# Output projection: four split buffers, chunks taken in pairs during the feed-forward's first steps, and another order of sends, loads and reciprocals

## The edit

- `out_aT_hi` and `out_aT_lo` have four buffers each instead of two. ScalarE rounds three chunks ahead of the product instead of one, VectorE computes the rest two chunks ahead.
- Six chunks instead of ten run ahead of the feed-forward's first step; the other ten are taken in pairs ahead of each of its next five steps (-5 to -1), instead of six taken singly ahead of steps -5 to 0.
- The sends of attention's last half and of the group before the last move out of attention's block to the front of the projection's SyncE stream (`o_sb` is allocated for the whole kernel for that).
- VectorE takes the last group's reciprocal ahead of the first chunk's sum instead of behind the second's; on SyncE the steps that follow on it are interleaved otherwise with the loads of chunks 4 to 15.

```diff
@@ -409,10 +409,10 @@
             return {"sync": sync, "tensor": tensor, "scalar": scalar, "vector": vector, "gpsimd": gpsimd}
 
         out_sem = {n: sem(f"out_{n}") for n in "aT_hi aT_lo proj resid".split()}
-        A_RING = 4
+        A_RING, AHEAD = 4, 6
         OUT_CHUNKS = ROWS // CHUNK
-        OUT_FIRST = 10
-        OUT_PARTS = OUT_CHUNKS - OUT_FIRST + 3
+        OUT_FIRST = 6
+        OUT_PARTS = 9
         a_loaded = [sem(f"a_loaded{i}") for i in range(A_RING)]
 
         def out_done(eng, name, c):
@@ -429,68 +429,89 @@
 
             s = out_sem
             CT = CHUNK // P
-            aT = [sb(ctx, f"out_aT_{part}", [P, 2, KD, CHUNK], F32R) for part in ("hi", "lo")]
+            aT = [sb(ctx, f"out_aT_{part}", [P, A_RING, KD, CHUNK], F32R) for part in ("hi", "lo")]
             proj_ps = (gu_ps[:, 0:2, :], hT_ps[:, :, :])
-            load_sums, send_inverse, spread_inverse, load_group, load_inverse, send_out = last_group["sync"]
+            send_last_half, send_out_before, load_sums, send_inverse, spread_inverse, load_group, load_inverse, send_out = \
+                last_group["sync"]
 
             def chunks(part):
 
                 if part == 0:
-                    return range(-1, OUT_FIRST)
-                return (OUT_FIRST - 1 + part,)
+                    return range(OUT_FIRST)
+                first = OUT_FIRST + 2 * (part - 1)
+                return range(min(first, OUT_CHUNKS), min(first + 2, OUT_CHUNKS))
 
             def sync(sp):
-                then = {A_RING: send_inverse, A_RING + 1: spread_inverse, A_RING + 2: load_group,
-                        A_RING + 3: load_inverse, A_RING + 5: send_out}
+                send_last_half(sp)
+                send_out_before(sp)
                 load_sums(sp)
-                for c in range(A_RING, OUT_CHUNKS):
+                for c in range(4, 8):
+                    load_out(sp, c)
+                send_inverse(sp)
+                spread_inverse(sp)
+                load_out(sp, 8)
+                load_group(sp)
+                load_inverse(sp)
+                load_out(sp, 9)
+                send_out(sp)
+                for c in range(10, OUT_CHUNKS):
                     if c == SEQ // CHUNK * (BATCH - 1):
                         sp.wait_ge(ao_stored, 32 * BATCH * GROUPS)
                     load_out(sp, c)
-                    if c in then:
-                        then[c](sp)
 
             def tensor(pe, part):
                 for c in chunks(part):
-                    if 0 <= c < OUT_CHUNKS:
-                        out_done(pe, "resid", c - 2)
-                        out_done(pe, "aT_lo", c)
-                        for t in range(CT):
-                            for k in range(KD):
-                                for n, (x, w) in enumerate(passes(aT, woT)):
-                                    last = T.matmul(proj_ps[c % 2][:, t // 2, (t % 2) * DIM:(t % 2 + 1) * DIM],
-                                                    x[:, c % 2, k, t * P:(t + 1) * P], w[:, k, :],
-                                                    start=k == 0 and n == 0, stop=k == KD - 1 and n == 2)
-                        last.then_inc(s["proj"], 1)
-                if part == OUT_PARTS - 3:
+                    out_done(pe, "resid", c - 2)
+                    out_done(pe, "aT_lo", c)
+                    for t in range(CT):
+                        for k in range(KD):
+                            for n, (x, w) in enumerate(passes(aT, woT)):
+                                last = T.matmul(proj_ps[c % 2][:, t // 2, (t % 2) * DIM:(t % 2 + 1) * DIM],
+                                                x[:, c % A_RING, k, t * P:(t + 1) * P], w[:, k, :],
+                                                start=k == 0 and n == 0, stop=k == KD - 1 and n == 2)
+                    last.then_inc(s["proj"], 1)
+                if part == AHEAD:
                     out_done(pe, "resid", OUT_CHUNKS - 2)
                 if part == OUT_PARTS - 1:
                     out_done(pe, "resid", OUT_CHUNKS - 1)
 
             def scalar(act, part):
+
+                def high(c):
+                    if c < OUT_CHUNKS:
+                        act.wait_ge(a_loaded[c % A_RING], 16 * (c // A_RING + 1))
+                        out_done(act, "proj", c - A_RING)
+                        S.copy(aT[0][:, c % A_RING, :, :], attn_in[c % A_RING]).then_inc(s["aT_hi"], 1)
+
+                if part == 0:
+                    for c in range(3):
+                        high(c)
                 for c in chunks(part):
-                    if c + 1 < OUT_CHUNKS:
-                        act.wait_ge(a_loaded[(c + 1) % A_RING], 16 * ((c + 1) // A_RING + 1))
-                        out_done(act, "proj", c - 1)
-                        S.copy(aT[0][:, (c + 1) % 2, :, :], attn_in[(c + 1) % A_RING]).then_inc(s["aT_hi"], 1)
+                    high(c + 3)
 
             def gpsimd(pool, part):
                 if part == 0:
                     last_group["gpsimd"](pool)
 
             def vector(dve, part):
+
+                def low(c):
+                    if c < OUT_CHUNKS:
+                        out_done(dve, "aT_hi", c)
+                        V.tensor_tensor(aT[1][:, c % A_RING, :, :], attn_in[c % A_RING],
+                                        aT[0][:, c % A_RING, :, :].bitcast(F32), ALU.subtract).then_inc(s["aT_lo"], 1)
+
+                if part == 0:
+                    for c in range(3):
+                        low(c)
+                    last_group["vector"](dve)
                 for c in chunks(part):
-                    if c + 1 < OUT_CHUNKS:
-                        out_done(dve, "aT_hi", c + 1)
-                        V.tensor_tensor(aT[1][:, (c + 1) % 2, :, :], attn_in[(c + 1) % A_RING],
-                                        aT[0][:, (c + 1) % 2, :, :].bitcast(F32), ALU.subtract).then_inc(s["aT_lo"], 1)
-                    if 0 <= c < OUT_CHUNKS:
-                        out_done(dve, "proj", c)
-                        rows = xs[:, c * CT:(c + 1) * CT, :].rearrange("p t c -> p (t c)")
-                        V.tensor_tensor(rows, proj_ps[c % 2].rearrange("p a c -> p (a c)"), rows,
-                                        ALU.add).then_inc(s["resid"], 1)
-                    if c == 1:
-                        last_group["vector"](dve)
+                    if c:
+                        low(c + 2)
+                    out_done(dve, "proj", c)
+                    rows = xs[:, c * CT:(c + 1) * CT, :].rearrange("p t c -> p (t c)")
+                    V.tensor_tensor(rows, proj_ps[c % 2].rearrange("p a c -> p (a c)"), rows,
+                                    ALU.add).then_inc(s["resid"], 1)
                 out_done(dve, "resid", 2 if part < OUT_PARTS - 1 else OUT_CHUNKS - 1)
 
             return {"sync": sync, "tensor": tensor, "scalar": scalar, "vector": vector, "gpsimd": gpsimd}
@@ -504,7 +525,7 @@
 
             base = phase * TILES
             s = ffn_sem
-            AHEAD, BEHIND = 6, 3
+            BEHIND = 3
 
             BOTH = ("dscale", "nscale", "rec")
 
@@ -1239,6 +1260,7 @@
             inverse = sb(top, "inverse", [P, PER_ROW], F32)
             o_group = sb(top, "o_group", [P, CHUNK], F32)
             o_inverse = sb(top, "o_inverse", [P, CHUNK], F32)
+            o_sb = sb(top, "o_sb", [P, CHUNK], F32)
             LAST = (BATCH - 1, GROUPS - 1)
 
             def before(b, g):
@@ -1253,6 +1275,13 @@
                 if isinstance(value, int) and value <= 0:
                     return
                 eng.wait_ge(s[name], value)
+
+            def send_half(sp, b, g, j):
+
+                n = b * GROUPS + g
+                once(sp, "o_sb", n * 2 + j, 1)
+                sp.dma_start(o_all[n, j, :, :], o_sb[:, :]).then_inc(s["o_sent"], 16)
+                sp.dma_start(sum_rows[n, j, :, :], o_sb[DH:P:VPAD, :]).then_inc(s["o_sent"], 16)
 
             def load_sums(sp, b, g):
 
@@ -1326,7 +1355,6 @@
                     ring.append(group_buffers(ctx, r))
                 probs = sb(ctx, "probs", [P, 2, 2, 2, CHUNK], F32)
                 diag_scores = sb(ctx, "diag_scores", [P, 2, 2, 2 * P], F32)
-                o_sb = sb(ctx, "o_sb", [P, CHUNK], F32)
                 scores = wide
                 o_ps, turn_ps = bank[0], bank[1:1 + BANKS]
                 max_bank = turn_ps[bank_of["turn_max",]]
@@ -1347,13 +1375,6 @@
                 with nc.Block() as block:
                     @block.sync
                     def _(sp):
-                        def send_half(b, g, j):
-
-                            n = b * GROUPS + g
-                            once(sp, "o_sb", n * 2 + j, 1)
-                            sp.dma_start(o_all[n, j, :, :], o_sb[:, :]).then_inc(s["o_sent"], 16)
-                            sp.dma_start(sum_rows[n, j, :, :], o_sb[DH:P:VPAD, :]).then_inc(s["o_sent"], 16)
-
                         fill(sp, 0, 1)
                         qkv_stored(sp)
                         sp.wait_ge(max_loaded[0], 16)
```

(9 more changed lines are left out.)

## The program it belongs to

```python
def fp4_linear(x, w):
    return jnp.einsum('bsk,nk->bsn', fp4_quant_dequant(x), fp4_quant_dequant(w))
...
def _L0_ffn_ref(x, w_gate, w_up, w_down):
    h = jax.nn.silu(fp4_linear(x, w_gate)) * fp4_linear(x, w_up)
    return fp4_linear(h, w_down)
...
def _L0_attn_ref(x, Wq, Wk, Wv, Wo):
    ...
    attn = _softmax(logits, axis=-1)
    out = jnp.einsum('bhqk,bhkd->bhqd', attn, v)
    out = out.transpose(0, 2, 1, 3).reshape(B, T, D)
    return out @ Wo.T
...
x = x + 0.5 * _L0_ffn_ref(_layernorm(x, axis=-1), w_gate, w_up, w_down)
x = x + _L0_attn_ref(_layernorm(x, axis=-1), Wq, Wk, Wv, Wo)
x = x + 0.5 * _L0_ffn_ref(_layernorm(x, axis=-1), w_gate, w_up, w_down)
```

## Baseline

| | before |
|---|---|
| time, median of 3 runs (lowest to highest) | 2151.62 us (2150.17 to 2153.31) |
| the profiled execution: time, span | 2154.04 us, 2152.3 us |
| TensorE busy, share of the span | 2026.7 us, 94% |
| VectorE busy | 1888.4 us, 88% |
| ScalarE busy | 1284.7 us, 60% |
| GpSimd busy | 1042.1 us, 48% |
| mean granted clock of TensorE | 0.974 |
| end of attention / first `ffn_h` of the last feed-forward, from the span's start | 1626.8 us / 1698.1 us |

### Profiler output for the unedited kernel

One profiled execution on the slowest core, in us unless ns is written; L12 is line 12 of the kernel. 1 busy time (PEld: TensorE's weight loads), 2 busy tenths in 40 slices (PEclk: granted clock), 3 DMA queues, 4 the chain that ended last, 5 costly groups with the idle time before them and its releaser, 6 DMA issues. The chain is left out here.

```text
span 2152.3 us, 43595 instructions
## 1 busy us (share of the span) xinstructions
PE 2026.7 (94%) x13410; PEld 1320.9 (61%) x13410; DVE 1888.4 (88%) x4301; ACT 1284.7 (60%) x2138; POOL 1042.1 (48%) x1651
## 2 busy tenths in 40 slices
PE   4899999998998999999999999999998799999998
PEld 3688888887884333333333333333336688888887
DVE  6799999997987889898989998999955799999996
ACT  4455555544763577777777777777784355555552
POOL 5788888884655011111111111111111588888884
PEclk8899999999997899999999999999999999999999
DMA  6000000001685445555544554555426000000000
GB/s 198 20 0 0 0 0 0 0 1 66 227 258 155 103 123 133 129 135 141 137 126 126 132 132 128 140 141 135 108 73 203 11 21 19 19 19 19 19 15 25
DMA packets 163507, 184.98 MB, mean 86 GB/s; under 512 B 57696, under 2 KB 109280, under 8 KB 163040
## 3 DMA queue, kind: packets, MB, share of 16 engines
q1 hardware_dynamic: 160672, 182.11, 30.3%
q10 hardware_dynamic: 2688, 1.05, 0.2%
HBM read 113.90 MB, written 85.98 MB: 93 GB/s over the span
## 5 line engine op out<-in xcount | busy, mean ns | idle before, releaser
L1598 POOL TENSOR_SCALAR_AFFINE_SELECT diag_scores<-diag_scores 128x256 f32<-128x256 f32 (+1 forms) x192 | 95.0, 495 | 597.1 <-ACT diag_scores L1561 593.2
L1634 DVE CUSTOM_DVE_ANT_0 gu_ps<-gu_ps,mask_qk 128x256 f32<-128x256 f32 x511 | 291.7, 597 | 70.2 <-PE gu_ps L1421 68.5
L1563 ACT ACTIVATE probs<-hT_ps 128x512 f32<-128x512 f32 (+3 forms) x320 | 273.8, 856 | 127.5 <-PE hT_ps L1443 75.0
L1421 PE MATMUL gu_ps<-k_stack,q_stack 96*128 96x512 bf16 (+3 forms) x994 | 317.7, 347 | 21.9 <-DVE part_max L1634 8.6
L772 PE MATMUL gu_ps<-wguT_hi,ffn_xT_hi 128*128 128x512 f32 (+1 forms) x768 | 312.1, 406 | 6.4 <-ACT ffn_silu L732 5.8
L1462 PE MATMUL gu_ps<-probs,v_group 128*17 128x512 f32 (+3 forms) x3072 | 310.0, 490 | 2.6 <-ACT probs L1568 1.3
L772 PE MATMUL gu_ps<-wguT_hi,ffn_xT_lo 128*128 128x512 f32 (+1 forms) x768 | 289.8, 377 | 0.0
L772 PE MATMUL gu_ps<-wguT_lo,ffn_xT_hi 128*128 128x512 f32 (+1 forms) x768 | 289.1, 376 | 0.0
L750 ACT ACTIVATE ffn_z<-xs,ffn_shift,ffn_rstd 128x256 f32 (+1 forms) x128 | 77.0, 602 | 348.3 <-POOL ffn_shift L701 348.3
L1563 ACT ACTIVATE probs<-av_ps 128x512 f32<-128x512 f32 (+3 forms) x320 | 274.9, 859 | 0.6 <-PE av_ps L1443 0.5
L1421 PEld LDWEIGHTS gu_ps<-k_stack,q_stack 96*128 96x128 bf16 x994 | 91.5, 98 | 290.7 <-DVE part_max L1634 157.3
(11 more groups left out here) (190 smaller groups left out, 4977.6 us busy)
## 6 DMA issues: line engine op xcount, KB each, us to landing
q_stack<-q_parts SPq DMA_DIRECT2D x192, 128.0 KB, 3.4
k_stack<-k_parts SPq DMA_DIRECT2D x192, 128.0 KB, 3.5
o_all<-o_sb SPq DMA_DIRECT2D x64, 256.0 KB
q_parts<-qkv_parts SPq DMA_DIRECT2D x32, 384.0 KB, 2.7
k_parts<-qkv_parts SPq DMA_DIRECT2D x32, 384.0 KB, 2.8
v_ones<-qkv_vst SPq DMA_DIRECT2D x16, 544.0 KB, 4.0
v_group<-v_ones SPq DMA_DIRECT2D x32, 272.0 KB, 5.1
xs<-in_L_attn_x SPq DMA_DIRECT2D x8, 1024.0 KB, 7.5
```

The costliest lines, as they stand in the source:

```text
L1421: mm = T.matmul(out[:, e, :], qs[0:STACK, h0 + e, t * P:(t + 1) * P], ks[0:STACK, h0 + e, c * CHUNK:c * CHUNK + w], start=True, stop=True)
L1563: S.activation(probs[:, pair, i % 2, :, first:w], scores[pair][:, :, first:w], ACT.Exp, scale=DH ** -0.5).then_inc(s[pr], 1)
L1598: G.affine_select(out=block_of, in_=block_of, compare_op=ALU.is_ge, fill=MASKED, base=0, pattern=[[0, 2], [0, count], [1, P]], channel_mul ...
L1634: last = V.tensor_tensor_reduce(out=ps[:, e * w:(e + 1) * w], in0=ps[:, e * w:(e + 1) * w], in1=mask_qk[:, CHUNK - w:CHUNK], scale=1.0, sc ...
```

## Timing with the edit

About level: a run takes 0.32% less time than it did.

The changed kernel took 2144.82 us (median of 8 runs, 2140.85 to 2147.87) against 2151.73 us of the kernel before (8 runs, 2149.83 to 2153.31): ratio 0.9968, 95% interval 0.9957 to 0.9978. That is 6.9 us or 0.32% faster. The span of the profiled execution is 2142.7 us, against 2152.3.

What follows compares the result with a forecast made beforehand. TensorE paces the chunks run ahead, the ring through z the single-chunk steps. Start 1627.4, six chunks by 1650.5, steps and a load wait to 1686.5, ffn_h at 1689 instead of 1698.10: 9 us less, 2143.0 us, range 2139.5 to 2148.5.

Steps and rivals of the forecast that it cites:

- 9 us of gain: Between attention and the first ffn_h: ffn_h starts at 1689 instead of 1698.10, and all 9 us reach the end.
- Six chunks are done at 1650.5: Chunks run ahead after attention: start 1627.4, first chunk on a slow clock, then 2.8 us a chunk, done at 1650.5.
- The last term: From step 0, put at 1686.5, to its first ffn_h: 2.6 us, giving 1689.
- A step with one chunk is held up by the ring through z, not by TensorE: Single-chunk steps: z, rounding, rest, sum, maximum, shift, z take 5.5 us, 2.7 us more than the chunk's matmuls.
- Two chunks in a step cost 6.5 us: Paired steps: four large VectorE operations, 4.6 us, plus some 1.9 us of small ones, about 6.5 us instead of 11.
- The other steps: Steps before the first ffn_h: 5.5, 6, 9 and 6.7 us, the 9 because the first transpose stands behind the pair's matmuls.
- The pairs are a part of the gain: Feed-forward's first steps: early rounding and two chunks per step together give about 6.5 us for two chunks instead of 11.
- The start 2 us earlier is worth 2 us: Leaving attention's block: without ScalarE's 2.79 us idle behind SyncE's last sends, it starts some 2 us earlier, at 1627.4.
- About 2 us of waiting for the load of chunk 10: After the first paired step: about 2 us of waiting, since chunk 10's load now stands behind the last attention output.
- The strongest way to the other side: ScalarE rounds in order: chunk 10 and later landing some 10 us late would stall z, giving 2154 us; chance of slower 0.05.
- the slow clock of the first chunk: Start of the output projection: the first chunk runs on a slow clock, later ones take 2.8 us each.

## Looking back

### Why the prediction came out right, and what in its sum did not

The main cause: ScalarE rounds, and VectorE computes the rest of, each chunk of the output projection two to three chunks ahead of its product, in four buffers. That takes the rounding out of the ring of waits z, rounding, rest, sum, maximum, shift, z which paced the feed-forward's first steps. Moved ahead, the rounding leaves steps with a single chunk at 4.33 to 4.39 us instead of 5.50. With this part alone, put on the kernel before, the time was 2144.25 us against 2150.63 us of the kernel before on that chip (ratio 0.9967), and the stretch from attention to the first `ffn_h` 63.55 us; with the whole change it was 63.56 us, before it 71.31. With the rest of the change, pairs, sends, loads and reciprocal, but each chunk prepared only one ahead, the stretch was 69.52 us and the ratio 0.9995. Some of the gain comes by way of TensorE's clock: before, the pauses of the ring left the 24 matmuls of chunk 14 at a granted clock of 0.52, and they took 4.41 us instead of 3.10 with the early rounding alone. That the early rounding alone equals the whole change is the sum of two other effects that cancel: with single chunks the new order of sends, loads and reciprocal shortened the stretch from 63.55 to 61.88 us, and taking the chunks in pairs lengthened it again to 63.56.

- The forecast was 2143.0 us, in a range of 2139.5 to 2148.5; measured were 2144.82. Forecast were 9 us of gain, from the first `ffn_h` at 1689; it came at 1689.85, and 0.5 us of that is an attention that ended sooner in the traced execution. The traced stretch is 7.75 us shorter, the medians differ by 6.9 us. The place of the first `ffn_h` is hit more closely than the terms of the sum, and that is luck: they missed by up to 1.4 us each, to both sides. (Added up as written, the terms put step 0 at 1686.2, not 1686.5.)
- *Six chunks are done at 1650.5.* They were done at 1649.5 (end of VectorE's aggregate for the first tile), 1 us sooner; ScalarE had started at 1626.56 instead of 1627.4. The last term, from the end of the fifth step to the first `ffn_h`, was forecast at 2.6 us and took 2.9.
- *A step with one chunk is held up by the ring through z, not by TensorE.* Right. With the early rounding single steps took 4.33 to 4.39 us instead of 5.50. The Trainium skill, page "Perfetto Trace Analysis", section "Tensor Engine Instruction", says that ScalarE, VectorE and GpSimd execute strictly in order. The trace agrees: before, the rounding of chunk 14 came right behind the z that stood ahead of it, at 1680.09 behind the z of 1679.58, while the product that it waits for, that of chunk 12, had been done since 1674.60.
- *Two chunks in a step cost 6.5 us.* Measured 6.65 from z to z. The other steps were forecast at 5.5, 6, 9 and 6.7 us; from aggregate to aggregate on VectorE (from the end of the wait for chunk 10 where there was one) they took 5.9, 6.4, 9.9 and 5.3. The first transpose did stand behind the pair's matmuls, at 1680.36.
- *The pairs are a part of the gain.* The prediction set 6.5 us for two chunks against 11 for two, and so gave pairs and early rounding one common price. This step was wrong in its attribution: with ten chunks ahead and six single ones, all else as changed, the ratio was 0.9958 and the stretch 61.88 us, 1.7 us shorter than with pairs. With pairs TensorE stood without work for 2.27 us ahead of tile 0 instead of 1.08; the granted clock was then at the 1.2 GHz level (0.50 in 1684 to 1686), and the projections of tile 0 took 4.86 us instead of 3.30.
- *The start 2 us earlier is worth 2 us.* Wrong. With the sends back in attention's block ScalarE started 2.5 us later and the stretch stayed, 63.49 us. The chain that brings chunk 10 starts with the sends, which are issued within 0.3 us of the same time in either place, and with the early start it was the longer one: VectorE waited 3.28 us for chunk 10, and 0.29 us with the later start. Only with the loads of chunks 10 and 11 ahead of the last send did the start count: 60.51 us with it, 62.99 without.
- *About 2 us of waiting for the load of chunk 10.* Mis-sized: 3.28 us. With these loads ahead of the send the wait was gone and the stretch 3.05 us shorter. Of the difference 0.6 us is VectorE, which was done with the first pair at 1655.4 instead of 1656, and 0.7 us the chunk, which was ready at 1658.7 instead of 1658. The longest piece of the chain to that load is the send of the reciprocals, 16 KB: issued behind four loads of 512 KB, with the DMA engines fully busy (share 1.03 in 1638 to 1640), it landed after 6.38 us; in the kernel before, issued at 1641.98 with them nearly idle (share 0.03 in the 2 us ahead of it), after 1.40 us. With the sends back in attention's block it was issued 3.0 us later behind the same four loads and landed 0.5 us later, which points to the loads ahead of it, the last of them issued later too, as what sets its landing. The Trainium skill, page "DMA: Bandwidth & Descriptors", section "Queues, rings and completion order", says that each DMA engine consumes the descriptors of a ring in order. The three landing times agree with that; no run here changed the order of these DMAs alone.
- The strongest way to the other side, loads that land 10 us late and stop z on ScalarE, was real in kind: z of tile 0 stood behind the rounding of chunk 10, from 1653.9, when its shift was ready, to 1658.58. In size it was 4.7 us for z and 3.28 us for VectorE, not 10.

### What to carry to other kernels

When stages overlap, look for the operation of the old stage that stands behind one of the new stage's in some engine's order, and move it a buffer ahead; that was worth 7.8 us of the stretch here, while regrouping the chunks in pairs cost 1.7. Before counting an earlier start as gain, follow the chain of the next transfer that isn't there yet: here the earlier start alone was worth nothing, the earlier loads alone 0.5 us at most, both together 3 us. When a part alone gives the time of the whole, test the other parts on top of it as well: here two of them cancelled. A small transfer that others wait for may belong ahead of large loads on the same queue; the reciprocals' 6.38 us against 1.40 point to it, but no run here moved them alone.

### What the runs showed of the hardware

The same 24 matmuls of chunk 0 took 5.49 us before, 4.62 us in the changed kernel, and between 4.62 and 5.48 us in the other kernels. They start at the 1.2 GHz level (granted clock 0.50 in 1632 to 1636 before), and the rise to 2.4 GHz fell into them or behind them: before, the matmuls went from 0.41 to 0.28 us each 5.7 us after the first one, in the changed kernel 3.5 us after it. The length of the pause ahead doesn't sort them: behind 5.8 us without a matmul they took 5.49 us (before), 5.14 (sends back in attention's block) and 4.63 (that, with the loads of chunks 10 and 11 first), behind 3.3 us 5.38 (single chunks) and 4.62 (the change).

Nor did the length of a pause tell what came after it further on. With pairs the 2.27 us without a matmul ahead of tile 0 were followed by a granted clock of 0.50, and before, 2.44 us ahead of chunk 14 by 0.52, while before, 2.81 us ahead of chunk 15 were followed by 1.00. Such a drop cost 1.6 us in the projections of tile 0 (4.86 against 3.30 us) and 1.3 us in the matmuls of chunk 14 (4.41 against 3.10). The prediction had the slow clock of the first chunk, but no drop further on, neither the one that the change took away nor the one that it brought; each is as large as some of the parts of the change under test.
